# Output products of the feed-forward moved into the loop that makes the inner rows

**Trace summary.** The page is one execution under the profiler, slowest core; times in us unless marked ns, Lnnn a source line. Parts: engine busy times, 40 slices in busy tenths (PEclk is TensorE's granted clock), DMA queues, the critical chain, the costliest instruction groups (busy, mean ns, idle before and its releaser), DMA issues. The chain is left out here.

```text
span 2208.2 us, 99658 instructions
## 1 busy us (share of the span) xinstructions
PE 1852.8 (84%) x37656; PEld 1293.5 (59%) x37656; DVE 1843.2 (83%) x3511; ACT 1614.8 (73%) x3328; POOL 1071.0 (49%) x1160
## 2 busy tenths in 40 slices
PE   4866678888885663899999996678999999999957
PEld 2444377777773332899999994334545555554422
DVE  8899889999995997699999997865888888888864
ACT  7899878888885996899999995465545554554432
POOL 1210089999992001688888873003454445444522
PEclk9966689999996665999999998899999999999989
DMA  1147775555551676555544550302222222222210
GB/s 36 37 115 164 178 156 119 127 120 122 124 119 34 149 172 159 108 108 109 108 106 106 109 109 21 99 27 89 86 77 84 81 85 78 81 85 79 64 55 20
DMA packets 434896, 215.53 MB, mean 98 GB/s; under 512 B 301195, under 2 KB 404267, under 8 KB 434680
## 3 DMA queue, kind: packets, MB, share of 16 engines
q1 hardware_dynamic: 431872, 212.24, 39.8%
q10 hardware_dynamic: 2936, 2.18, 0.3%
HBM read 161.35 MB, written 52.86 MB: 97 GB/s over the span
## 5 line engine op out<-in xcount | busy, mean ns | idle before, releaser
L1024 PE MATMUL pQ<-QM,QX 128*128 128x96 f16 x2880 | 300.3, 227 | 1.9 <-issue 1.9
L1022 PE MATMUL pQ<-neigh_lo,QX 128*128 128x64 f16 x2880 | 293.4, 195 | 3.1 <-issue 3.1
L1022 PEld LDWEIGHTS pQ<-neigh_lo,QX 128*128 128x128 f16 x2880 | 277.0, 103 | 3.2 <-issue 3.2
L1024 PEld LDWEIGHTS pQ<-QM,QX 128*128 128x128 f16 x2880 | 275.4, 104 | 2.1 <-issue 2.1
L2674 POOL TENSOR_TENSOR MT<-cb,decay 128x512 f32 (+1 forms) x128 | 174.8, 1386 | 207.8 <-DVE half L2585 152.7
L1582 PE MATMUL pQ<-QM,QX 128*128 128x64 f16 x2880 | 232.1, 206 | 0.0
L1580 PE MATMUL pQ<-neigh_lo,QX 128*128 128x32 f16 x2880 | 227.4, 182 | 0.0
L1580 PEld LDWEIGHTS pQ<-neigh_lo,QX 128*128 128x128 f16 x2880 | 218.9, 103 | 2.8
L1120 POOL TENSOR_TENSOR Dm<-Sc,mx 128x450 f32<-128x450 f32 x192 | 183.1, 954 | 72.3 <-DVE mx L1080 72.3
L1582 PEld LDWEIGHTS pQ<-QM,QX 128*128 128x128 f16 x2880 | 212.4, 104 | 0.2
L1446 POOL TENSOR_TENSOR QT<-QT,R 128x450 f32<-128x450 f32 x192 | 183.1, 953 | 37.2 <-DVE R L1514 28.3
(11 more groups left out here) (457 smaller groups left out, 5259.4 us busy)
## 6 DMA issues: line engine op xcount, KB each, us to landing
QM<-scratch_q SPq DMA_DIRECT2D x192, 240.0 KB, 2.7
QX<-scratch_q SPq DMA_DIRECT2D x768, 60.0 KB, 2.3
scratch_q<-QT SPq DMA_DIRECT2D x124, 360.0 KB, 4.8
Wo<-in_out_proj SPq DMA_DIRECT2D x64, 256.0 KB, 2.6
Wg<-in_in_proj SPq DMA_DIRECT2D x62, 256.0 KB, 2.7
Wh<-in_in_proj SPq DMA_DIRECT2D x62, 256.0 KB, 2.8
W_s<-in_in_proj SPq DMA_DIRECT2D x20, 256.0 KB, 2.6
CT<-scratch_c SPq DMA_DIRECT2D x192, 11.2 KB, 2.1
```

The costliest lines, as they stand in the source:

```text
L1022: nc.tensor.matmul(pQ[:, p, u // PB, o + 32:o + BW], qx[u], W["neigh_lo"][:, 0:O], start=False, stop=True, skip_group_check=True)
L1024: last = nc.tensor.matmul(pQ[:, p, u // PB, o:o + BW], qx[u], qm[u], start=False, stop=True, skip_group_check=True)
```

**Timings so far.**

- median of 3 runs: 2221.31 us (2210.07 to 2223.37)
- profiled execution, its own time: 2210.05 us
- its span: 2208.2 us
- TensorE (PE) busy: 1852.8 us, 84%
- VectorE (DVE) busy: 1843.2 us, 83%
- ScalarE (ACT) busy: 1614.8 us, 73%
- GpSimd (POOL) busy: 1071.0 us, 49%
- mean granted TensorE clock: 0.916

**Computes.**

```python
def _qlora_linear(x, wq, A, B):
    w = jnp.tile(wq, (1, 4))
    base = x @ w.T
    lora = x @ A.T @ B.T
    return base + lora * LORA_SCALING
gate = jax.nn.silu(_qlora_linear(x, w1q, a1, b1))
up = _qlora_linear(x, w3q, a3, b3)
return _qlora_linear(gate * up, w2q, a2, b2)
...
x = x + _L0_ffn_ref(_layernorm(x, axis=-1), L0_ffn_w1q, L0_ffn_a1, ...)
```

**Change tried.** Pieces (q, r), three products of token group q with inner row r, are made for the rows 0 and 1 before the loop of pieces is over: five in the turns 7 to 11, three after the last turn's products. Groups 0 and 1 use the two banks `pt`, group 2 a new bank `pr`, group 3 a bank of gate. The split of a finished row of `uf` stands two turns earlier, and so does the split of `w2`. The wait for `la2` stands behind the last row's products of the first group.

```diff
--- before.py
+++ after.py
@@ -2725,6 +2725,7 @@
 
         HT = 4 * FR
         LR = 38
+        EARLY = {7: (0, 0), 8: (1, 0), 9: (2, 0), 10: (0, 1), 11: (1, 1)}
         UP = 2.0 ** 10
         ident = sb("ident_f", [128, 128])
         w13 = sb("w13_f", [128, 2, FFH])
@@ -2760,6 +2761,7 @@
         pl = ctx.enter_context(nc.psum_tensor("pl_f", [128, 512], F32))
         pg = ctx.enter_context(nc.psum_tensor("pg_f", [128, 2, 512], F32))
         pu = ctx.enter_context(nc.psum_tensor("pu_f", [128, 2, 512], F32))
+        pr = ctx.enter_context(nc.psum_tensor("pr_f", [128, 512], F32))
         i_in = sem("i_in_f")
         w_in = sem("w_in_f")
         a_in = sem("a_in_f")
@@ -2803,6 +2805,10 @@
 
             return pt[:, d, :] if d < 2 else pu[:, d - 2, :]
 
+        def out_of(q):
+
+            return (pt[:, 0, :], pt[:, 1, :], pr[:, :], pg[:, 0, :])[q]
+
         def u_of(n):
 
             return uf[:, n // 4, :] if n % 4 == 0 else u[:, n % 2, :]
@@ -2847,7 +2853,7 @@
                 if n >= 2:
                     act.wait_ge(la2_mm, n - 1)
                 nc.scalar.activation(u16[:, n % 2, 0, :], u_of(n), ACT.Copy).then_inc(u_high, 1)
-                if n % 4 == 3 and n >= 4:
+                if n % 4 == 1 and n >= 4:
                     act.wait_ge(uf_ready, 3 * (n // 4))
                     nc.scalar.activation(uf16[:, 0, n // 4 - 1, :], uf[:, n // 4 - 1, :], ACT.Copy).then_inc(uf_high, 1)
             act.wait_ge(uf_ready, 3 * FR)
@@ -2908,10 +2914,10 @@
                 if n >= 2:
                     dve.wait_ge(la2_mm, n - 1)
                 v.tensor_tensor(u16[:, n % 2, 1, :], u_of(n), u16[:, n % 2, 0, :], ALU.subtract).then_inc(u_split, 1)
-                if n == 5:
+                if n == 3:
                     v.scalar_tensor_tensor(W2[:, 1, :, :], w2[:, :, :], UP, W2[:, 0, :, :], ALU.mult, ALU.subtract)\
                         .then_inc(w2_split, 1)
-                if n % 4 == 3 and n >= 4:
+                if n % 4 == 1 and n >= 4:
                     r = n // 4 - 1
                     dve.wait_ge(uf_high, r + 1)
                     v.tensor_tensor(uf16[:, 1, r, :], uf[:, r, :], uf16[:, 0, r, :], ALU.subtract).then_inc(uf_split, 1)
@@ -2922,7 +2928,7 @@
             v.tensor_scalar(la2[:, :], pl[0:4, :], 0.5, None, ALU.mult).then_inc(la2_ready, 1)
             for q in range(TT):
                 dve.wait_ge(out_mm, q + 1)
-                v.scalar_tensor_tensor(res[:, q, :], (pg if q < 2 else pu)[:, q % 2, :], 1.0 / UP, x2[:, q, :],
+                v.scalar_tensor_tensor(res[:, q, :], out_of(q), 1.0 / UP, x2[:, q, :],
                                        ALU.mult, ALU.add).then_inc(res_ready, 1)
 
         @block.gpsimd
@@ -2977,6 +2983,13 @@
                                             L16[32 * i:32 * i + 6, :], start=False, stop=True)
                 last.then_inc(gu_mm, 1)
 
+            def piece(q, r):
+
+                pe.wait_ge(uf_split, r + 1)
+                for a, b in ((0, 0), (0, 1), (1, 0)):
+                    nc.tensor.matmul(out_of(q), uf16[:, a, r, q * 128:(q + 1) * 128], W2[:, b, r, :],
+                                     start=r + a + b == 0, stop=False)
+
             pe.wait_ge(x_split, 1)
             passes(0)
             passes(1)
@@ -2990,17 +3003,21 @@
                 pe.wait_ge(u_ready, n - 1)
                 passes(n)
                 adapters(n)
+                if n == 7:
+                    pe.wait_ge(w2_split, 1)
+                if n in EARLY:
+                    piece(*EARLY[n])
                 low_rank(n - 1)
+            piece(2, 1)
+            pe.wait_ge(u_ready, HT - 1)
+            piece(3, 0)
+            piece(3, 1)
             low_rank(HT - 1)
-            pe.wait_ge(w2_split, 1)
-            pe.wait_ge(la2_ready, 1)
-            pe.wait_ge(uf_split, FR)
             for q in range(TT):
-                po = (pg if q < 2 else pu)[:, q % 2, :]
-                for r in range(FR):
-                    for a, b in ((0, 0), (0, 1), (1, 0)):
-                        nc.tensor.matmul(po, uf16[:, a, r, q * 128:(q + 1) * 128], W2[:, b, r, :],
-                                         start=r + a + b == 0, stop=False)
+                piece(q, FR - 1)
+                if q == 0:
+                    pe.wait_ge(la2_ready, 1)
+                po = out_of(q)
                 nc.tensor.matmul(po, la2[:, q * 128:(q + 1) * 128], b2[:, :], start=False, stop=True).then_inc(out_mm, 1)
```

**Predicted.** The chain of waits through TensorE, ScalarE and VectorE in the last 52 us was taken as the bound. Gross gain 7.9 us less 3.3 us gave 4.6 us off 2221.3 us: 2216 us, range 2205 to 2222.

**Outcome.** The edit hardly moved the run time (-0.35%).

| | before | after |
|---|---|---|
| median of 20 runs | 2212.52 us (2206.68 to 2224.68) | 2206.90 us (2203.49 to 2213.16) |
| mean of the 20 runs | 2215.46 us | 2207.43 us |
| runs at 2218 us or more | 9 | 0 |
| profiled execution, its time and span | 2210.05, 2208.2 us | 2207.28, 2205.5 us |
| end of the B16 split to the start of the last residual addition | 51.62 us | 46.61 us |

The ratio is 0.9965, 95% interval 0.9949 to 0.9980: the kernel is faster by about 7.7 us, with 4.4 to 11.3 us in the interval. The last row of the table cuts out what lies ahead of the changed stretch.

What follows compares the result with a forecast made beforehand.

Steps and rivals of the forecast that it cites:

- The clock term: First output group, slow by 1.69 us at the lower clock: moving products away gains perhaps 1.2 us of that.
- The base: Time of the kernel before, 2221.3 us, from which the 4.6 us gain was subtracted.
- The products taken from the end: Output groups at the end: 24 of 36 products leave, at 0.228 us each, saving 5.5 us.
- The wait ahead of the groups: Before the output groups: one 0.60 us VectorE split and the 0.60 us halving leave the wait, saving 1.2 us.
- The last pauses: TensorE's last pauses of 1.22 and 0.85 us: nine moved products fit there almost free.
- The cost in the loop: Loop: fifteen products in pieces of 0.68 us add 2.3 us; the tenth turn's wait for the split adds about 1 us.
- The way to the other side: Loop: pieces delay low-rank products and u16 buffers; 1.7 us a turn over five turns loses 8.5 us, giving 2222 us.

Runs made afterwards that it cites:

- the kernel with 3, 6, 9 and 9 products a group: The changed kernel without the five pieces in the loop, three pieces kept in the last pause: median 2206.08 us, ratio 0.9973.

**Why the prediction was only partly right.**

The change was forecast to save 4.6 us, for a time of 2216 us. It was measured faster by 0.35%, about 7.7 us (ratio 0.9965, interval 0.9949 to 0.9980), at a median of 2206.9 us. The time was forecast 9.1 us too long: 8.8 us of that lie in the time of the kernel before from which it was reckoned, and by the ratio the gain was forecast 3 us too small. Both go back to one thing, the two groups into which the times of the kernel before fall. In what follows a piece is three products of one group of 128 tokens with one inner row, and the output groups are the four rows of products that end the kernel.

**The main cause of the measured gain** is that TensorE's last pauses are filled with output products. This takes the products from the bare end of the kernel, and it keeps the clock up for the output groups. With three pieces in the last pause alone, none in the loop, the kernel took 0.9973 of the time before (0.9957 to 0.9989). With the five pieces in the loop alone it took 1.0008 (0.9990 to 1.0026), and with the early splits alone, every product where it was, 1.0012 (0.9995 to 1.0030).

- **The clock term was mis-sized; this is the step that failed.** The prediction took 1.2 us of gain from the 1.69 us by which the first output group is slow in the trace of an execution of 2210 us, as if the clock always came back after that group. It does not. In a trace of the unchanged kernel at 2220.02 us all four groups ran at the low clock, 3.9 to 4.0 us for nine products, and the output took 22.88 us; in one at 2211.76 us, which came to its first output product within 0.02 us of the same time, it took 14.61 us. So 8.3 us more are at stake, and 20 of the 51 timed runs of the kernel before were at 2218 us or more. If all of them are such executions, which one trace shows and the rest only suggests, that is 20/51 x 8.3 = 3.3 us on average (an estimate); with the 5.0 us between the first trace of the kernel before and that of the changed one the sum is 8.3 us, within the interval. With 15 products that nobody reads in the same pauses and all work left in place, none of ten runs was above 2213.2 us. The changed kernel had none above 2213.2 us in 20 either, but that says less: its end is shorter, and 12 products at 0.44 us with four pairs at 2.0 us would be 13.3 us in place of its 8.3 (an estimate), so that an execution at the low clock throughout could hide among its times.
- **The base was wrong, for the same reason.** 2216 us was reckoned from 2221.3 us, the median of three runs of which two were long ones; over 20 runs it is 2212.5 us, so that the time forecast for the change lies above the kernel before. The base came from long executions and the clock term from a trace of a short one. The prediction saw the spread of 2210 to 2223 us, took it for noise and put it into its range alone. It was the clue to the term that it sized too small.
- **The products taken from the end: right in size.** Forecast were 5.5 us for 24 products of the 36 and 1.2 us of clock, 6.7 us; the output groups went from 14.12 to 8.32 us, 5.8 us less. The 0.9 us that is missing is the last fp32 pair, which took 2.01 us in place of 1.07 since the clock fell there again; the prediction had no term for that.
- **The wait ahead of the groups: right.** One split by VectorE and the halving of the low-rank sum, 0.60 us each, were to leave it, 1.2 us; measured 1.17 us, from the start of the last low-rank product to that of the first output product.
- **The last pauses: right.** Nine products were to be almost free in the pauses of 1.22 and 0.85 us, and the stretch that holds them, between the second low-rank products of the last two quarters, became 0.25 us shorter.
- **The cost in the loop: 1.1 us too high.** Forecast 3.3 us for five pieces, of which 1 us is the wait for the split in turn 10; measured 2.2 us, of which 0.92 us is that wait. But it was a loss worth noticing: without the five pieces in the loop the feed-forward from the B16 split (VectorE's last work ahead of the loop's first turn) to the last addition took 46.91 us, against 46.61 us with them. They add to the loop nearly what they take from the end.
- **The way to the other side**, low-rank products pushed back until the loop loses over 1.7 us a turn, did not come about: the loop lost 2.2 us in all.

The Trainium skill, "TensorE: Matmul & The Clock Gate", section "HAM oscillation — how this bites in real kernels", describes matmul bursts that start at the low clock after waits of some 3 to 5 us between them, each time anew. The traces agree that a burst can start so, with nine products at 4.00 us in place of 2.05 us, but here no single pause ahead of it was so long: they were 1.21, 0.85 and 1.26 us. Part 1 of the same page of the Trainium skill says that the number of matmuls at the low clock at the start of one kernel differs from run to run. The traces show such a difference at this kernel's end: some nine in one execution of the unchanged kernel, and nearly all of the 36 in another.

What stays open: of the 12.3 us between the two groups of the first 20 runs (mean 2222.2 against 2209.9 us) the traces explain 8.3 us; in the 31 later runs of before the distance was 8.9 us. And the filled pauses made the first group 1.6 us shorter, but the mean is no lower than that of the shorter runs of before. The changed kernel's mean is 2.5 us below that of the shorter 11 runs of before, where the two traces differ by 5.0 us. So how often the changed kernel itself runs its end at the low clock is not shown, by one trace of it. Nor is it shown why, after the same work, the clock comes back after 4 us in one execution and after 22 us in another.

**What to carry to other kernels.**

Look for the last pauses of TensorE ahead of a long row of matmuls that nothing covers: work moved into them pays twice, once by leaving the end and once by the clock. Moving the same work into a loop in which TensorE is nearly the limit brought 0.3 us for 15 products. And when the times of a kernel fall into two groups some 10 us apart, take traces of both before sizing a change; here a trace of the shorter group had the low clock for the first 4 us of its output, and one of the longer group for 22 us.

**What the runs showed of the hardware.**

- In the executions of 2211.76 and 2220.02 us TensorE paused for 1.21 us, made one low-rank product of 0.38 us and paused for 0.85 us; in this second pause its granted clock fell from 1.00 to 0.50 (2.4 to 1.2 GHz), with 1.26 us of pause still to come. In the first trace, with pauses of 1.22 and 0.85 us up to there, it was still 1.00 behind the second low-rank product and fell some 2 us later than in those two, in the last pause. In the two executions, whose output began within 0.02 us of each other, it came back some 4 us into the output groups in one and some 22 us in the other, though TensorE had no idle time among the groups in either.
- Work that follows short pauses can stay at the low clock as long as it lasts: with the last pause open (0.89, 0.76 and 0.46 us idle) and 21 products and four fp32 pairs behind it, the clock was still 1.00 up to the first output product, fell within 0.5 us of its start, and was 0.50 for the rest of the 17.3 us of the end.
- In the changed kernel the clock fell during the output groups themselves, near 2199 us, with no idle time ahead of it: three fp16 products and one fp32 pair with four rows alternate there. In the kernel with 3, 6, 9 and 9 products a group it stayed up.
